# The tail of a routed feed-forward kernel: seven of eight adds go from VectorE to GpSimd

### What is the reference?

```
vals, idx = jax.lax.top_k(probs, TOP_K)                # TOP_K = 2
weights = vals / (jnp.sum(vals, axis=-1, keepdims=True) + EPS)
cw = zeros((T, E)).at[arange(T)[:, None], idx].set(weights)
y = einsum('tef,efh->teh', silu(x @ W1 + b1), W2) + b2
out = einsum('te,teh->th', cw, y) + SHARED_SCALE * shared
x = x + out                                            # out of the block
```

### What does the change do?

POOL gets a loop behind its last scatter: for the chunks 0 to 6 it waits for DVE's part and for ACT's, and adds them. DVE does the multiply-adds of all eight chunks in a row and then the add of chunk 7 alone, under a semaphore of its own. DVE's wait for a buffer's write goes.

```
         for n in range(NCH):
-            sp.wait_ge(s["o_r"], n + 1)
+            if n < NCH - 1:
+                sp.wait_ge(s["o_r"], n + 1)
+            else:
+                sp.wait_ge(s["last_r"], 1)
             sp.dma_start(outv[...], ob[n % OG]...).then_inc(s_fin[n % OG], 16)
...
             for n in range(NCH):
                 dve.wait_ge(s_og[n % OG], 16 * (n // OG + 1))
-                if n >= OG:
-                    dve.wait_ge(s_fin[n % OG], 16 * (n // OG))
                 o, g = ob[n % OG], og[n % OG]
                 for q in range(CH):
                     last = nc.vector.scalar_tensor_tensor(o[:, q, :], g[:, q, 0, :], wt[:, 0, CH * n + q:CH * n + q + 1], xs[:, CH * n + q, :], ALU.mult, ALU.add)
                 last.then_inc(s["o_c"], 1)
-                dve.wait_ge(s["og_w"], n + 1)
-                dve.wait_ge(s["o_c"], n + 1)
-                nc.vector.tensor_tensor(o[:, :, :], o[:, :, :], g[:, :, 1, :], ALU.add).then_inc(s["o_r"], 1)
+            dve.wait_ge(s["og_w"], NCH)
+            dve.wait_ge(s["o_c"], NCH)
+            nc.vector.tensor_tensor(o[:, :, :], o[:, :, :], g[:, :, 1, :], ALU.add).then_inc(s["last_r"], 1)
...
         for j in range(LAST_ROUND):
             send(ROUNDS - 1, j)
+
+        for n in range(NCH - 1):
+            pool.wait_ge(s["o_c"], n + 1)
+            pool.wait_ge(s["og_w"], n + 1)
+            nc.gpsimd.tensor_tensor(ob[n][:, :, :], ob[n][:, :, :], og[n][:, :, 1, :], ALU.add).then_inc(s["o_r"], 1)
```

More of the change, by code:

```diff
@@ L1014, in experts_phase @@
     list_r = sem("f_list_r")
-    s = {n: sem("f_" + n) for n in "xt_ps listc pad_i_r rec_r xhi_r xlo_r h_ps h_r y_ps y_r ysh_r wt_d wt_e wtc wt_r o_c og_w o_r".split()}
+    s = {n: sem("f_" + n) for n in "xt_ps listc pad_i_r rec_r xhi_r xlo_r h_ps h_r y_ps y_r ysh_r wt_d wt_e wtc wt_r o_c og_w o_r last_r".split()}
     s_in, s_out = ([sem(f"f_{n}{j}") for j in range(XB)] for n in ("in", "out"))
```

### What does the profiler show before the change?

One profiled execution on the slowest core, in us unless ns is written; L12 is line 12 of the kernel. 1 busy time (PEld: TensorE's weight loads), 2 busy tenths in 40 slices (PEclk: granted clock), 3 DMA queues, 4 the chain that ended last, 5 costly groups with the idle time before them and its releaser, 6 DMA issues.

```text
span 579.7 us, 14620 instructions
## 1 busy us (share of the span) xinstructions
PE 487.4 (84%) x4142; PEld 348.5 (60%) x4178; DVE 387.0 (67%) x1257; ACT 321.9 (56%) x727; POOL 270.3 (47%) x526
## 2 busy tenths in 40 slices
PE   3668999889889899998899878998899999999900
PEld 2223455555555555555555445897699999999900
DVE  4568676787687778877887745457565555655437
ACT  2214767666756676676766666543344544445524
POOL 4436313435634653564446445444026566666630
PEclk9998999999999999999999999998899999999975
DMA  8272331342222212221232100002302222222147
GB/s 260 60 224 58 103 86 45 89 116 68 57 57 67 73 43 77 64 59 54 80 83 60 29 14 19 19 11 84 87 16 73 80 74 71 80 74 73 45 155 280
DMA packets 63100, 45.94 MB, mean 79 GB/s; under 512 B 8787, under 2 KB 58555, under 8 KB 63052
## 3 DMA queue, kind: packets, MB, share of 16 engines
q1 hardware_dynamic: 58508, 36.92, 22.4%
q0 software_dynamic: 4544, 8.44, 4.4%
HBM read 25.19 MB, written 20.78 MB: 79 GB/s over the span
## 4 chain that ended last, share of the span: by engine, by line
PE 38%; issue 23%; POOL 16%; DVE 10%; DMA 5%; SPq 4%; POOLq 2%; another core or an unknown queue 1%; ACT 1%; DVEq 0%; ACTq 0%
PE ps L1093 15%; PE ps L1082 4%; PE ps L1084 4%; PE ps L1083 4%; POOL xrows L434 3%; PE ps L714 3%; DMA ka<-dk 2%; DVE negmax L942 2%; PE ps L689 2%; POOL y L404 2%; PE ps L702 2%; POOL t L403 2%; POOL t L402 2%; POOL t L401 2%; DMA xs<-L_attn_x 2%
## 5 line engine op out<-in xcount | busy, mean ns | idle before, releaser
L942 DVE TENSOR_REDUCE negmax<-ps 128x2 f32<-128x512 f32 x256 | 171.5, 680 | 70.4 <-PE ps L689 36.3
L499 ACT ACTIVATE probs<-ps 128x512 f32<-128x512 f32 x256 | 138.6, 595 | 48.1 <-PE ps L702 47.5
L689 PE MATMUL ps<-ka,qa 128*128 128x512 bf16 x220 | 78.5, 397 | 23.6 <-DVE negmax L942 12.3
L702 PE MATMUL ps<-qa,ka 128*128 128x256 bf16 x512 | 79.2, 273 | 7.0 <-DMA qa<-mT 6.5
L434 POOL DMA_INDIRECT xrows<-xrow,slot x64 | 63.6, 994 | 20.7 <-issue 20.7
L714 PE MATMUL ps<-probs,vx 128*32 128x256 f32 x1024 | 69.5, 385 | 0.0
L1313 POOL DMA_INDIRECT orows<-vx,probs x40 | 42.1, 1052 | 51.4 <-DVE vx L1251 41.3
L702 PEld LDWEIGHTS ps<-qa,ka 128*128 128x128 bf16 x512 | 45.4, 100 | 31.3 <-ACT probs L499 11.9
L401 POOL TENSOR_TENSOR t<-y 128x2 f32<-128x2 f32 x48 | 9.4, 196 | 111.3 <-DVE y L827 105.6
L689 PEld LDWEIGHTS ps<-ka,qa 128*128 128x128 bf16 x256 | 23.8, 98 | 55.4 <-DVE negmax L942 39.9
L1313 POOL DMA_INDIRECT orows<-vx,ka x38 | 39.8, 1047 | 21.4 <-DVE vx L1251 13.3
(11 more groups left out here) (209 smaller groups left out, 1125.8 us busy)
## 6 DMA issues: line engine op xcount, KB each, us to landing
qa<-dq SPq DMA_DIRECT2D x32, 128.0 KB, 2.1
ka<-dk SPq DMA_DIRECT2D x128, 32.0 KB, 1.9
probs<-xrows SPq DMA_DIRECT2D x20, 129.0 KB, 2.2
ka<-xrows SPq DMA_DIRECT2D x19, 129.0 KB, 2.1
dq<-qk_parts SPq DMA_DIRECT2D x16, 128.0 KB, 2.3
dk<-qk_parts SPq DMA_DIRECT2D x16, 128.0 KB, 2.3
w1f<-L_ffn_W SPq DMA_DIRECT2D x1, 2048.0 KB, 8.9
records<-L_ffn_W SPq DMA_DIRECT2D x8, 256.0 KB, 3.2
```

The lines of the kernel that those rows point to most:

```text
L499: nc.scalar.activation(probs[g % 2][:, 2 * (k % 2) + a, :, :].rearrange("p q t -> p (q t)"), ps_st[a], ACT.Exp).then_inc(s["exp_r"], 1)
L689: nc.tensor.matmul(ps_s1[q][:, :, :], qa[par][:, g, q * P:(q + 1) * P], ka[par][:, g, j:j + 2, :], start=True, stop=True).then_inc(s["s1_p ...
L702: last = nc.tensor.matmul(ps_st[a][:, q * S:(q + 1) * S], ka[bp][:, g, j, q * P:(q + 1) * P], qa[bp][:, g, :], start=True, stop=True)
L942: nc.vector.tensor_reduce(negmax[:, q, 2 * u:2 * u + 2], ps_s1[q], AX.X, ALU.max, negate=True).then_inc(s["max_r"], 1)
```

### How fast was the old version?

| | |
|---|---|
| median of 3 runs | 583.43 us (582.27 to 586.09) |
| the profiled execution: its time | 581.56 us |
| its span | 579.7 us |
| busy share of the span: PE, DVE, ACT, POOL | 84%, 67%, 56%, 47% |
| moved by DMA | 45.94 MB, mean 79 GB/s |

### What happened to the run time?

New time over old: 1.0067, so slower.

The changed kernel takes 586.84 us (median of 19 runs) against 582.66 us for the kernel before (19 runs): the ratio is 1.0067, with a 95% interval of 1.0047 to 1.0086, so it is slower by 0.7%, about 3.9 us. The ratio is that of the means of the fast runs: one run of each kernel, of 822.58 us before and 594.56 after, was slow and is left out. In the rows DVE is VectorE, POOL is GpSimd, ACT is ScalarE, and SP issues the transfers; a q behind a name is the engine's instruction queue.

What follows compares the result with a forecast made beforehand. Only the last 22 us change, limited by DMA: last scaling 572.6, last add 573.3, last write 2.65 us later and slightly delayed, at 576.5 against 579.7. The 3.2 us gain gives 580.2 us, range 578.0 to 582.8.

Steps and rivals of the forecast that it cites:

- DVE's multiply-adds then need 8 x 1.14 = 9.1 us: In the tail, DVE without seven adds of 0.69 us (4.8 us) needs 1.14 us per chunk, finishing its multiply-adds at 570.8.
- About 1.2 us per add: POOL's seven adds in the tail, about 1.2 us each, stay just behind ACT, the seventh ending near 572.1.
- the way to the other side: In the tail, POOL and DVE slow each other on SBUF; POOL's add takes 2.3 us and the kernel 585.5 us.
- The span ends 2.65 us later with the last write: At the kernel's end, the last write closes the span 2.65 us after DVE's last add, slightly delayed by earlier writes.
- The DMA does not allow all of it: Tail transfers limit the gain to 3.2 us: last add at 573.3, not 572.7, and last write at 576.5.
- The 16.4 us of full transfer: The tail's 6.3 MB of loads and writes, at about 385 GB/s, keep the DMA busy to about 575.6.
- The removed wait never ran: DVE's wait for a buffer's write, with eight chunks and eight buffers, never ran; removing it is worth nothing.

### Why was the prediction wrong?

The prediction was 580.2 us in a range of 578.0 to 582.8, a gain of 3.2 on the 583.43 known then; measured were 586.84 us, slower by 0.67% (interval of the ratio 1.0047 to 1.0086). The main cause is in two parts, both from giving POOL work in the tail. DVE's multiply-add is held while an add of POOL's runs (1.35 us instead of 0.34), so a chunk took 2.06 us where it had taken 1.85. And POOL's program ends 6.5 us behind its last instruction; with that instruction at the end of the kernel, 2.6 us of it stood open.

Point by point:

- "DVE's multiply-adds then need 8 x 1.14 = 9.1 us": this step failed first. They took 15.8 us from the first to the end of the last. In each chunk beside an add of POOL's, one of the four took 1.35 us instead of 0.34, held while the add of 1.30 us ran; the three others kept their 0.34. With records that overlap a little this made 2.06 per chunk, where the four alone take 1.14. The change took 0.71 us of add off DVE's chunk (1.85 less 1.14) and put 0.92 us of standing still in its place; seven times the difference is 1.5 us, and DVE's last add came 1.3 later. With POOL's adds cut to one column the multiply-adds went back to 0.35 at most, under the same loads and writes; with POOL adding in four chunks only, four chunks were slow and the last three took 1.13 us each.
- "About 1.2 us per add" for POOL was nearly right: 1.26 to 1.31, of which up to 0.2 lie beside a multiply-add that was still under way. The prediction named the mutual slowing of the two engines as the way to the other side, but as a longer add on POOL (2.3 us), and held that only an add above 2.0 us would undo the gain. The add stayed short; DVE paid. A row with the mean duration of POOL's add says nothing of what it does to its neighbour.
- "The span ends 2.65 us later with the last write": this step failed as well. The prediction took the last write for the end and put the end of POOL's program at nothing. After the change the last write had landed 2.4 us behind the last add, as before, but the end of the span came another 2.8 us later, with POOL's DRAIN, the closing instruction, which ended 6.5 us behind POOL's last add. In the kernel before, one memset of 128x1 on POOL behind DVE's last add made the kernel slower by 0.71% (interval 0.43 to 1.00%), with DVE and DMA unmoved.
- "The DMA does not allow all of it": right in kind, short in size. With the adds of seven chunks left out and POOL idle the gain was 0.32% (0.13 to 0.51%), 1.9 us, where the prediction had 3.2 for the DMA's limit. The 16.4 us of full transfer, reckoned at 385 GB/s, measured 16.9 there, or about 370 GB/s (the kernel before had moved 359 between 559 and 575 us), and 1.8 us, not 0.9, lie between the last full slice and the end of the span.
- "The removed wait never ran": right by the code, eight chunks in eight buffers.

The sum as the runs have it, from the kernel before: -1.9 us for a tail without the adds, +3.1 for POOL's adds and their taking turns with DVE (last write landed at 22.7 us instead of 19.6 behind the first load), +2.6 for POOL's late end: +3.8, against 3.9 in the comparison. Without the late end the change would still have lost 1.2. Without the taking turns little would have been won either: had POOL and DVE run side by side, POOL's seventh add could not have started before ACT's scaling, at about 13.0 us behind the first load's issue by the run with small adds; with 1.3 us for the add and 6.5 for the end of the program that is 20.8, and 0.2 more to the end of the span, against 21.6 before: about 0.6 us left. This last figure is an estimate from those rows; such a kernel was not run.

On the exclusion, the Trainium skill, page "SBUF — State Buffer", section "Who interferes with whom", states that a DVE instruction with two SBUF inputs contends with a GpSimd instruction that reads SBUF, and that the one that comes second is blocked entirely rather than slowed by a share. The trace agrees: multiply-adds of 1.35 us beside adds of 1.30, and others at 0.34 right next to them; and an add that begins during a multiply-add ends 1.12 us after it, all seven times. In the section "Summary: rules for kernel authors" the same page advises to schedule whichever of the two is off the critical path; here both were on it: DVE's last add came 1.3 us later, and POOL's end closed the span.

What was not tried: whether a DVE instruction with one SBUF input would have run beside POOL's add here, and what in POOL's end takes the 6.5 us. The kernel issues its scatters from POOL, and whether a kernel without them has the same 6.5 us stays open.

### What carries over to other kernels?

Before moving half of a chain of elementwise work from DVE to GpSimd, do not take the larger of their times, if both read two tensors in SBUF, the on-chip memory, but count how long GpSimd's instruction will hold DVE. Here an add of 1.30 us on GpSimd held DVE for 0.92, more than the 0.71 that it took off. Such a move pays only if it is the other way round, or if DVE is idle in that time. Look at the least, median and largest duration of a line, not at the mean: a whole instruction of the other engine in the largest one is the sign of it. And look at what closes the program on every engine: an engine that had long been done may have an expensive end that only shows when it is given the last work.

### What did the runs show of the hardware?

The end of POOL's program took 6.4 to 6.5 us behind POOL's last instruction in all six traces, whether that was a scatter, a TensorTensor of 128x512, one of 128x1 or a memset of 0.10 us; DVE's DRAIN ended with its last instruction (703 ns from 579.5, beside an add of 0.69), and ACT's with its last too (1.30 us from 573.5, beside work of 1.28). One memset of 128x1 at the end of the kernel cost 4.1 us.

POOL's TensorTensor and DVE's ScalarTensorTensor, both with two inputs in SBUF, held each other up, one waiting for the other's instruction to end: a multiply-add grew from 0.34 to 1.35 us beside an add of 1.30, with no idle time in front of it in the profile, and an add of one column grew from 0.19 to 0.27 beside a multiply-add under way.
